# Mixing and routing stages: order of loads, early operands, a stacked one-pass delta, and moved rank products

## What was changed

In the mixing phase the tokens of the first two tiles are loaded, then the weights of layer 1, then the other six tiles, and then five operands of the routing phase. The routing phase finds these in SBUF. There the delta product takes 96 stacked rows (the high part of the ranks twice and the low part once, against the high, low and high part of `bmat`) in fp32r in place of 32 rows in fp32. The filler matmuls (`keep_going`) stand behind the fold. The adapter mask is made on GpSimd. The rank products of tiles 2 and 3 stand before the first delta's add, and those of tiles 4 to 7 before the first pick of adapters, in place of after the first gates. In the iteration the LoRA product stands ahead of the turn of the next x2.

```diff
 # mix_phase, sync
-            sp.dma_start(xtok[:], dram["xtok"]).then_inc(x_in, 16)
+            sp.dma_start(xtok[:, 0:2], dram["xtok"][:, 0:2]).then_inc(x_in, 16)
             for dst, src in ((w1t, "w1t"), (a1h, "a1h"), (b1, "b1"), (lime, "lime")):
                 sp.dma_start(dst[:], dram[src]).then_inc(w1_in, 16)
+            sp.dma_start(xtok[:, 2:], dram["xtok"][:, 2:]).then_inc(x_in, 16)
+            for src in ("a2T", "w2t", "rw2", "lime_re", "bmat"):
+                sp.dma_start(k.ahead[src][:], dram[src]).then_inc(ahead_in, 16)
+            sp.wait_ge(ahead_in, 80)
 # mix_phase, vector
                 if first:
                     dve.wait_ge(x_in, 16)
+                else:
+                    dve.wait_ge(x_in, 32)
 # route_phase, sync
-            for dst, src in ((lime, "lime_re"), (bmat, "bmat")):
-                sp.dma_start(dst[:], dram[src]).then_inc(lime_in, 16)
-            for dst, src in ((a2T, "a2T"), (w2t, "w2t"), (rw2, "rw2")):
-                sp.dma_start(dst[:], dram[src]).then_inc(fold_in, 16)
 # route_phase, gpsimd
+            pool.tensor_copy(bparts[:], bmat[:]).then_inc(bparts_ready, 1)
+            pool.wait_ge(bparts_ready, 1)
+            pool.tensor_tensor(bparts[R1:2 * R1, :], bmat[R1:2 * R1, :], bparts[R1:2 * R1, :].bitcast(F32), ALU.subtract)\
+                .then_inc(bparts_ready, 1)
+            pool.wait_ge(r_in, 32)
+            pool.wait_ge(bparts_ready, 2)
+            pool.tensor_copy(amask[:], ids_i[:]).then_inc(amask_ready, 1)
+            pool.wait_ge(amask_ready, 1)
+            pool.tensor_scalar(amask[:], amask[:], k.c("adapter"), None, ALU.is_equal).then_inc(amask_ready, 1)
             pool.wait_ge(w2_in, 32)
 # route_phase, tensor
-            keep_going(k, pe, pb[:, 1, :], 4)
-            pe.wait_ge(fold_in, 48)
             for c in range(KC):
                 pe.matmul(pb[:, 0, :], a2T[:, c, :], w2t[:, c, :], start=(c == 0), stop=(c == KC - 1))
...
             fold.then_inc(fold_done, 1)
-            pe.wait_ge(lime_in, 32)
+            keep_going(k, pe, ph[:, 0, :], 4)
...
-                pe.transpose(pt[0:R1, s, 0:P], zs[:, s, :], k.c("ident")).then_inc(zpT_done, 1)
+                pe.transpose(pt[0:3 * R1, s, 0:P], zs[:, s, :].bitcast(F32), k.c("ident")).then_inc(zpT_done, 1)
...
-                pe.matmul(ph[:, s, :], zpT[:, s, :], bmat[:], start=True, stop=True).then_inc(delta_done, 1)
+                pe.matmul(ph[:, s, :], zpT[:, s, :], bparts[:], start=True, stop=True).then_inc(delta_done, 1)
...
                 for s in S2:
                     turn_hw(it, s)
+                if first:
+                    pe.wait_ge(w2_in, 32)
+                for s in S2:
+                    lora(it, s)
                 if not last:
                     for s in S2:
                         turn_x2(it + 1, s)
-                if first:
-                    pe.wait_ge(w2_in, 32)
-                for s in S2:
-                    lora(it, s)
-                if not last:
                     for s in S2:
                         adapt(it + 1, s)
 # route_phase, vector
+                link(dve.tensor_copy(zp3[:, a:b, 0:2, :], bc(zp[:, a:b], 2, 2)))
+                link(TT(zp3[:, a:b, 2, :], zp[:, a:b], zp3[:, a:b, 0, :].bitcast(F32), ALU.subtract))
...
             for s in S2:
                 fetch(s, s)
-            dve.wait_ge(r_in, 32)
-            link(dve.tensor_copy(amask[:], ids_i[:]))
-            link(TS(amask[:], amask[:], k.c("adapter"), None, ALU.is_equal))
+            ranks(2, 4)
             for s in S2:
                 add_delta(0, s, True)
-            ranks(2, 4)
+            ranks(4, TILES)
+            dve.wait_ge(amask_ready, 2)
             for s in S2:
                 pick_adapter(0, s)
...
                 gates(link, it)
                 assert link.n == PER, link.n
-                if first:
-                    ranks(4, TILES)
```

More of the change, by code:

```diff
@@ L596, in mix_phase @@
     ph = ctx.enter_context(nc.psum_tensor("ph", [P, 2, 512], F32))
-    w1_in, x_in = k.sem("w1_in"), k.sem("x_in")
+    w1_in, x_in, ahead_in = k.sem("w1_in"), k.sem("x_in"), k.sem("ahead_in")
     gate_done = k.sem("gate_done")
@@ L835, in route_phase @@
     NRH = E2 + E2 * R2
-    lime = sb("lime_re", [P, R1, E1])
-    bmat = sb("bmat", [R1, D])
+    a2T, w2t, rw2, lime, bmat = (k.ahead[x] for x in ("a2T", "w2t", "rw2", "lime_re", "bmat"))
+    bparts = sb("bparts", [3 * R1, D], F32R)
     b2t = sb("b2t", [P, KC, AD2 * RC2])
-    a2T = sb("a2T", [P, KC, AD2 * RC2])
     low_base = sb("low_base", [AD2 * RC2, D])
@@ L843, in route_phase @@
     amask = sb("amask", [P, TOK])
-    rw2 = sb("rw2", [P, KC, NRH])
-    w2t = sb("w2t", [P, KC, D])
     lb2 = sb("lb2", [E2 * R2, D])
@@ L860, in route_phase @@
     mixed = sb("mixed", [P, TILES, R1, E1])
-    zp = sb("zp", [P, TILES + 2, R1])
-    zs = sb("zs", [P, 2, R1])
-    zpT = sb("zpT", [R1, 2, P])
+    zp = sb("zp", [P, TILES, R1])
+    zp3 = sb("zp3", [P, TILES + 2, 3, R1], F32R)
+    zs = sb("zs", [P, 2, 3 * R1], F32R)
+    zpT = sb("zpT", [3 * R1, 2, P], F32R)
     x2 = sb("x2", [P, 2, D])
@@ L895, in route_phase @@
     x3res = dram["x3res"].rearrange("(t p) d -> t p d", p=P)
-    lime_in, fold_in = k.sem("lime_in"), k.sem("fold_in")
+    bparts_ready = k.sem("bparts_ready")
     passed = k.sem("passed_route")
@@ L1001, in _ @@
                 ranks(0, s, True)
+            pe.wait_ge(bparts_ready, 2)
             for s in S2:
@@ L1022, in body @@
                     turn_hw(it, s)
-                if not last:
-                    for s in S2:
-                        turn_x2(it + 1, s)
                 if first:
@@ L1030, in body @@
                 if not last:
+                    for s in S2:
+                        turn_x2(it + 1, s)
                     for s in S2:
@@ L1046, in keep_ranks @@
                 act.wait_ge(zpT_done, it * 2 + s + 1)
-                act.copy(zpT[:, s, :], pt[0:R1, s, 0:P]).then_inc(zpT_kept, 1)
+                act.copy(zpT[:, s, :], pt[0:3 * R1, s, 0:P]).then_inc(zpT_kept, 1)
             def keep_x2(it, s):
@@ L1129, in _ @@
             link(TT(pr[:], pr[:], bc(st[:, 0, :], 2, E1), ALU.mult))
-            dve.wait_ge(lime_in, 32)
             def ranks(a, b):
@@ L1138, in ranks @@
                          in1=k.z1[:].rearrange("p (t r) -> p t r", r=R1)[:, a:b], op0=ALU.mult, op1=ALU.mult))
-            link(dve.memset(zp[:, TILES:], 0.0))
+                link(dve.tensor_copy(zp3[:, a:b, 0:2, :], bc(zp[:, a:b], 2, 2)))
+                link(TT(zp3[:, a:b, 2, :], zp[:, a:b], zp3[:, a:b, 0, :].bitcast(F32), ALU.subtract))
+            link(dve.memset(zp3[:, TILES:].bitcast(F32), 0.0))
             ranks(0, 2)
@@ L1144, in fetch @@
                     dve.wait_ge(zpT_done, t - 1)
-                dve.tensor_copy(zs[:, s, :], zp[:].rearrange("p t r -> p (t r)")[:, bass.ds(t * R1, R1)]).then_inc(zs_ready, 1)
+                dve.tensor_copy(zs[:, s, :], zp3[:].rearrange("p t o r -> p (t o r)")[:, bass.ds(t * (3 * R1), 3 * R1)].bitcast(F32))\
+                    .then_inc(zs_ready, 1)
             def add_delta(it, s, first):
@@ L2139, in build @@
         k.ds1 = k.sb("dl1", [P, TILES * E1], F32, high, "right")
+        k.ahead = {"a2T": k.sb("a2T", [P, KC, AD2 * RC2], F32, high, "right"), "w2t": k.sb("w2t", [P, KC, D], F32, high, "right"),
+                   "rw2": k.sb("rw2", [P, KC, E2 + E2 * R2], F32, high, "right"),
+                   "lime_re": k.sb("lime_re", [P, R1, E1], F32, high, "right"), "bmat": k.sb("bmat", [3 * R1, D], F32, high, "right")}
         mix_phase(k)
@@ L2198, in layouts @@
     d["lime_re"] = a(rep(f["L1_ffn_LiMEs"].T))
-    d["bmat"] = f["L1_ffn_Bmat"]
+    d["bmat"] = a(np.tile(f["L1_ffn_Bmat"], (3, 1)))
     d["ids_b"] = a(rep(np.repeat(f["itok_B_3_7"], NS)))
```

## The computation

```python
x = x + _L1_ffn_ref(_L1_cond_ref(x, itok, weights), W, b, A, Bmat, LiMEs)
x = x + _L2_ffn_ref(_L2_cond_ref(x, A, B, ids), W_base, b_base, W_router, lora_A, lora_B)

# _L1_cond_ref: per sample, a 32x32 mixing matrix chosen by the condition
return jnp.einsum('bct,bcd->bdt', x, weights[condition])
# _L1_ffn_ref: H = x W^T + b, z = x A (rank 32); expert weights from global maxima, softmax, top 2, sigmoid
p_mix = jnp.einsum('bte,er->btr', weights_full, LiMEs)
delta = jnp.einsum('btr,ro->bto', z * p_mix, Bmat) * scaling
return H + delta
# _L2_cond_ref: adapter by sample
Bx = jnp.einsum('bni,bri->bnr', x, B[ids]); out = jnp.einsum('bnr,bor->bno', Bx, A[ids])
# _L2_ffn_ref: router top 2 of 8 experts, LoRA rank 16, plus x W_base^T + b_base
```

## Baseline

| | us |
|---|---|
| median of 3 runs | 1551.74 |
| lowest and highest | 1550.67, 1553.91 |
| the profiled execution's own time | 1551.55 |
| its span | 1549.4 |
| TensorE busy | 1443.8 (93%) |
| VectorE busy | 989.9 (64%) |
| ScalarE busy | 641.0 (41%) |
| GpSimd busy | 733.9 (47%) |

### Profiler output for the unedited kernel

One profiled execution on the slowest core, in us unless ns is written; L12 is line 12 of the kernel. 1 busy time (PEld: TensorE's weight loads), 2 busy tenths in 40 slices (PEclk: granted clock), 3 DMA queues, 4 the chain that ended last, 5 costly groups with the idle time before them and its releaser, 6 DMA issues. The chain is left out here.

```text
span 1549.4 us, 30305 instructions
## 1 busy us (share of the span) xinstructions
PE 1443.8 (93%) x8091; PEld 1181.8 (76%) x8091; DVE 989.9 (64%) x2543; ACT 641.0 (41%) x1797; POOL 733.9 (47%) x860
## 2 busy tenths in 40 slices
PE   2889779999899999999899999899999999899998
PEld 2878447888688888888787888688888888787777
DVE  8634651786677777777442677577777877445443
ACT  1011123666455555555111666455555555312211
POOL 6041231666666666665400566666667666100300
PEclk9999899999999999999999999999999999999999
DMA  5700314101576776675213110367767767311101
GB/s 176 277 35 1 128 62 150 42 27 27 169 204 204 208 211 201 204 219 158 95 50 121 56 47 24 90 202 216 207 199 209 219 203 209 108 47 60 60 27 41
DMA packets 190840, 201.01 MB, mean 130 GB/s; under 512 B 26531, under 2 KB 150467, under 8 KB 189636
## 3 DMA queue, kind: packets, MB, share of 16 engines
q1 hardware_dynamic: 145188, 110.17, 23.3%
q0 software_dynamic: 27456, 81.95, 17.6%
q10 hardware_dynamic: 18144, 8.27, 1.8%
HBM read 189.72 MB, written 10.57 MB: 129 GB/s over the span
## 5 line engine op out<-in xcount | busy, mean ns | idle before, releaser
L1569 POOL DMA_INDIRECT vb<-in_vrows,vidx x256 | 247.7, 968 | 124.1 <-issue 69.9
L1734 DVE CUSTOM_DVE_ANT_0 smin<-sps,mask 128x576 f32<-128x576 f32 x256 | 193.7, 757 | 140.0 <-PE sps L1593 113.1
L1621 PE MATMUL ops<-pT,vb 128*128 128x128 f32 x2048 | 271.2, 276 | 0.3 <-DMA vb<-in_vrows,vidx 0.3
L1454 POOL TENSOR_TENSOR qc<-qc,qs 128x256 f32<-128x256 f32 x160 | 158.7, 1010 | 226.7 <-DVE qs L1434 226.6
L1667 ACT COPY pT<-tps 128x512 f32<-128x512 f32 x256 | 150.2, 587 | 276.5 <-PE tps L1603 273.8
L1621 PEld LDWEIGHTS ops<-pT,vb 128*128 128x128 f32 x2048 | 249.5, 192 | 0.6 <-DMA vb<-in_vrows,vidx 0.5
L1564 POOL DMA_INDIRECT kq<-in_kpages,kidx x186 | 181.5, 976 | 87.9 <-POOL vidx L1557 50.1
L1690 ACT ACTIVATE pm<-smin,low 128x544 f32<-128x544 f32 x256 | 191.8, 749 | 45.4 <-DVE low L1734 42.2
L1591 PE MATMUL sps<-kq 128*128 128x288 f32 x512 | 167.9, 410 | 6.3 <-issue 2.5
L1603 PE MATMUL tps<-cst,pm 128*128 128x128 f32 x1024 | 157.6, 277 | 16.3 <-DVE pm L1754 15.9
L1603 PEld LDWEIGHTS tps<-cst,pm 128*128 128x128 f32 x1024 | 122.8, 141 | 60.8 <-DVE pm L1754 41.6
(11 more groups left out here) (349 smaller groups left out, 2538.9 us busy)
## 6 DMA issues: line engine op xcount, KB each, us to landing
kq<-in_kpages SPq DMA_DIRECT2D x770, 64.0 KB
kq<-in_wqkv SPq DMA_DIRECT2D x48, 256.0 KB, 2.7
toep<-scratch_kpad SPq DMA_DIRECT2D x16, 512.0 KB, 5.1
worw<-in_wo SPq DMA_DIRECT2D x28, 256.0 KB, 2.7
rtab<-scratch_ropetab SPq DMA_DIRECT2D x2, 2048.0 KB, 10.4
scratch_vnew<-qc SPq DMA_DIRECT2D x64, 64.0 KB, 1.8
vb<-in_vrows,vidx POOLq DMA_INDIRECT x256
vn<-scratch_vnew ACTq DMA_DIRECT2D x64, 64.0 KB
```

The lines of the kernel that those rows point to most:

```text
L1454: half = pool.tensor_tensor(cos_part[:, :, o], cos_part[:, :, o], sin_part[:, :, 1 - o], ALU.add)
L1569: pool.indirect_dma_start(vb[:, s, c, :], None, vrows, bass.IndirectOffsetOnAxis(vidx[:, s, c:c + 1], 0)).then_inc(v_in[s], 16)
L1621: last = pe.matmul(ops[:, s, h * P:(h + 1) * P], vb[:, s, c, h * HD:(h + 1) * HD], pT[:, us, c * P:(c + 1) * P], start=(h == 0 and c == 0) ...
L1734: dve.tensor_tensor_reduce(out=sm[:, us, :].rearrange("p (j n) -> p j n", j=2), in0=sps[:, us, :, 0:CA], in1=mask[:].rearrange("p (j n) -> ...
```

## Measured

Faster: a run takes 0.7% less time than it did.

| | before | after |
|---|---|---|
| median, us | 1550.67 (5 runs, 1548.80 to 1553.91) | 1539.97 (5 runs, 1535.66 to 1543.42) |
| the profiled execution's own time | 1551.55 | 1539.86 |
| its span | 1549.4 | 1538.0 |
| TensorE busy | 1443.8 | 1434.5 |
| VectorE busy | 989.9 | 994.3 |

The ratio is 0.993, 95% interval 0.9907 to 0.9953: of 1550.67 us that is 10.9 us faster, by the interval between 7.3 and 14.4. The forecast was 1543.4 us, 8.3 us faster than the 1551.74 known then.

A forecast was written before the change was run, and what follows sets the result against it. Mixing and routing were taken as chains of short dependent steps whose gain reaches the end whole. 2.5 + 1 + 3.9 + 0.9 = 8.3 us takes 1551.7 to 1543.4 us, between 1539.0 and 1548.3.

The forecast's parts named there:

- Mixing: Mixing start: w1 cast before the zmT transposes end, so ScalarE copies zmT and the mixing matmuls follow 2.5 us earlier.
- The load itself: Mixing start: with 1.5 MB of tokens behind w1, its cast, ended at 83.86 before, should end before 81.3.
- Ramp of routing: Routing before its iterations: fold runs earlier, ScalarE's two copies leave the path, one-pass delta is shorter; 1 us gained.
- its way to a slower kernel: Routing: moved rank products, slowed by GpSimd's casts, delay pick and gates; GpSimd's weight splits late; 1554 us, slower 0.04.
- First iteration: Routing, hw to adapter matmuls: rank products leave, LoRA products fill the gap before the turns; 3.9 us gained.
- Later iterations: Routing, three later turns: LoRA products put into the gap before them gain perhaps 0.3 us each, 0.9 us.
- The shorter delta is otherwise hidden behind the gates: Routing: beyond the terms counted, the shorter delta was taken as hidden behind the gates, with no further gain.

## Looking back

### Why the prediction was right in its sum and wrong in its parts

The main cause of the gain, and the largest part that could be traced, is the start of the mixing phase. Loading the tokens of two tiles, and not of all eight, ahead of w1 (the weights of layer 1) brought the phase from 87.7 to 82.5 us. With that edit alone the kernel took 1545.5 us where the one before took 1552.1 beside it (ratio 0.997, 0.9956 to 0.9984), with mixing at 82.2 us. It is not the only part that came with a gain: the changed kernel with all tokens loaded ahead of w1 again took 1544.9 us (ratio to before 0.9955, 0.9934 to 0.9977), though its mixing phase took 90.5 us. Routing was 3.1 us shorter there, and stages whose code is untouched were 6.1 us shorter.

- **Mixing, forecast 2.5 us: it was 5.2.** The mechanism named was right: ScalarE's copy of zmT stood behind its casts of w1. It came 2.3 us earlier. The term was mis-sized, since it left out TensorE's clock: before, TensorE waited 2.85 us for that copy, and the granted clock over 6.8 us behind the wait was 0.50, which is 1.2 GHz; in the changed kernel the wait was 0.55 us and the granted clock 1.00. The forecast reckoned with TensorE cooling in routing and not here. Three filler matmuls (matmuls whose result nobody reads) in that wait, with no load moved, shortened mixing by 2.4 us in one run. The Trainium skill, "TensorE: Matmul & The Clock Gate", section "HAM oscillation — how this bites in real kernels", tells of a kernel whose TensorE waits about 3 to 5 us for each load and then starts at half rate. The trace shows the same behind a shorter wait of 2.85 us, with 2.05 us for eight matmuls that took 1.13 in the changed kernel. The 5.2 us come from one execution of each kernel: in five executions with the new order of loads mixing took 82.2 to 83.8 us.
- **The load itself.** 1.5 MB were moved out of w1's way, and ScalarE's wait for the weights ended 2.3 us earlier (11.6 to 9.3 us from the first load), near the 2.6 that the forecast asked for when it had the cast of w1 end before the transposes. So this step held. The copy then started 0.2 us behind the end of the transposes, so little more was to be had.
- **Ramp of routing, forecast 1 us gained: the gated ranks stood 2.0 us later.** The forecast had layer 2's folded weights made earlier, the one-pass delta shorter, and TensorE free hardly sooner. The fold no longer waited for its load, but with the fillers put behind it it ran 6.56 us, not 3.70. The first add of the delta stood 14.5 us into the phase, as before. Then the five rank products (VectorE instructions that make the expert-weighted ranks) of tiles 4 to 7, now ahead of the first pick of adapters, took 5.8 us on VectorE beside GpSimd's casts and adds, and the pick stood at 21.6 us, not 19.2. The prediction had this mechanism, as its way to a slower kernel, and gave it no share of the sum. With the products put back behind the gates they took 3.4 us, the pick stood at 17.6 us, and routing took 71.5 us, not 73.2, in one run. But routing took 71.9 us in another kernel with the moved products, so the 1.7 us are not shown to be their cost; what is shown is that the move held up the pick. The Trainium skill, "SBUF — State Buffer", section "Who interferes with whom", says that VectorE and GpSimd share one pair of ports under an exclusive lock, and that a reduce never contends on this chip; the rows agree: the reduce took 1.22 us in both places, while the other four grew from 1.22, 0.29, 0.29 and 0.29 us to 2.00, 0.68, 1.23 and 0.58.
- **First iteration, forecast 3.9 us: 4.3 us** from gated ranks to the next adapter product (9.2 to 4.9). The forecast put it down to rank products gone from the stretch, TensorE cooling meanwhile, and the LoRA product filling the gap. The size was near, and the parts are only partly shown: with the rank products back behind the gates the stretch was 6.1 us, and with the LoRA product back behind the transposes of the next x2 (its turn) 5.2, so most of the gain is there without either one. The one-pass delta was in both runs, and its share was not measured. The cooling is in the rows: before, TensorE stood 2.52 us there and then ran its LoRA products at half clock (3.53 us, the next two iterations 1.88 and 2.27).
- **Later iterations, forecast 0.3 us gained in each of three: none.** Only two iterations behind the first have a next one to turn for, so the forecast counted one too many. Measured from one routing product to the next, the second iteration grew from 11.9 to 13.0 us and the third stayed at 13.3. The one-pass delta ends sooner, so TensorE waits 1.2 us for the gated ranks, and behind the wait the LoRA product took 3.56 us where it had taken 1.88. "The shorter delta is otherwise hidden behind the gates" left out that idle time there can cost clock. One filler matmul in that wait brought the LoRA product to 1.98 us, the two iterations to 11.4 and 11.6, and the kernel in one run to 1537.3 us. What decides whether the clock falls is open: with the rank products put back, the third iteration had a wait of 1.17 us, no filler, and a LoRA product of 1.98 us. The new order itself may have gained: with the LoRA product put back behind the turn these iterations took 13.5 and 13.6 us, not 13.0 and 13.3.
- **Sum.** Forecast 8.3 us, 2.5 of it mixing and 5.8 routing; the two phases gave 5.2 and 1.8, 7.0 together. So it is in part luck that the sum came near: mixing gave twice its term, routing a third of its own, and the rest came from where nothing was forecast. The 1.8 is itself loose, since routing took 73.2 and 71.9 us in two kernels with the changed routing code, and 75.0, 74.7 and 74.4 in three with the old. What the measured 10.9 has beyond the 7.0 lies in stages whose code is untouched. Of the 4.1 us in the first projection and attention, about 1.2 are clock: projection began with about 5.9 us at 1.2 GHz before (granted clock 0.51 over its first 6 us) and 3.4 after (0.72), from where the half clock of routing's end happened to stop. The kernel with the mixing edit alone had 0.51 too. Another 2.4 are TensorE's waits for VectorE in attention, 8.8 us before and 6.4 after, shown below.

The waits of TensorE in the first projection and attention of the kernel before (line waited for: us, times, longest):

```profile
PE tps L1603 <- DVE pm L1754: 8.8, 29, 0.7
...
PE sps L1591 <- DMA kq<-in_kpages: 2.3, 1, 2.3
```

The same of the kernel with the mixing loads alone, whose routing is that of before:

```profile
PE tps L1606 <- DVE pm L1757: 6.2, 26, 0.6
...
PE sps L1594 <- DMA kq<-in_kpages: 1.4, 1, 1.4
```

The same of the changed kernel with all tokens loaded ahead of w1 again:

```profile
PE tps L1609 <- DVE pm L1760: 6.7, 29, 0.6
...
PE sps L1597 <- DMA kq<-in_kpages: 1.2, 1, 1.2
```

So these waits were shorter with the mixing loads alone and with everything else alone. The kernel with the fillers in mixing, which has neither, had 8.4 and 2.3, as before. Each is one execution, and why some have the longer waits and others the shorter is left open; the 2.7 us beyond the 7.0 and the 1.2 are not put down to a part of the change, and the interval of the ratio is 7 us wide. What the early loads of the fold's operands alone are worth was not tried, nor the stacked delta alone.

### What to carry to other kernels

Price a wait of TensorE twice: its length, and the time behind it at half clock. A wait of 2.85 us here cost about 2.9 us more (5.2 us of mixing less the 2.3 of the earlier load), and filling one of 1.2 us gave about 1.6 us in each of two iterations, though behind one such wait without a filler the clock had stayed high. Before an operation is shortened ahead of a fixed wait, see what TensorE does in the time won; a filler matmul can be worth more than the shortening. Before work is moved on VectorE, look what GpSimd runs at the new place: the same products took 3.4 us alone and 5.8 beside it.

### What the runs showed of the hardware that was not expected

- TensorE's granted clock was 0.50 over 6.8 us behind a wait of 2.85 us, and 1.00 through the same matmuls where the wait was 0.55 us or filled.
- A wait of only 1.16 us, with narrow or short products ahead of it, was followed by LoRA products of 3.56 us in place of 1.98; in another kernel a wait of 1.17 us was followed by 1.98.
- Putting 1.5 MB behind the weights brought them 2.3 us forward (11.6 to 9.3 us from the first load; the same order gave 8.5 to 10.1 us in four more executions). With the same 1.5 MB ahead again, as a load of its own, and five more loads queued behind, they landed at 13.2 us; one execution can't tell how much of the 1.6 us is the split.
- With GpSimd at work a cast of 128x256 elements on VectorE took 1.23 us in place of 0.29, and a reduce of 128x1024 its 1.22 us in both cases.
